# Sixty-four soft experts in passes of eight: pairs of experts on partition halves, a ring of seven weight slots, four experts in column tiles

## The edit

- Two experts form a pair. The first-layer weights of a pair are one transfer onto 128 partitions (64 for each expert, three input features each, 9216 B in a run), the second-layer weights another (six hidden rows of one expert on each partition, 4608 B in a run). The 768 hidden units and 192 features are reordered to suit, in the strides of `dispatch` and of the Gelu.
- The ring has seven pairs (14 experts). Four are loaded while the tokens are made, three more in a block of their own right after it, when the token buffers are free.
- The loop is unrolled into one block without barriers: eight passes of four pairs. In each, the four pairs' products are issued round the four column tiles; first-layer products have K 64 and three parts instead of K 96 and two. Biases come in by a product with a selection of the identity.
- Outputs go from SBUF to SBUF by small transfers on the GpSimd queue while the next pass runs, half of the last pass's on the SyncE queue.
- `dispatch` makes slot inputs by 18 products per image (64 weight columns, 32 moving columns) instead of 6 (96 and 64).
- `combine` is unrolled, without the copies, with the statistics of one pair of tiles behind the addition of the next.

```diff
-WBUF = 8
+RING = 7
+HELD = 4
+PAIRS = NE // 2
+PASSES = PAIRS // 4
+K3 = C // 64
...
-        w1b = se("w1b", [H2 + 1, WBUF, 2, HID])
-        w2b = se("w2b", [128, WBUF, HJ, C])
-
-        def load_first(sp, e, n):
-
-            src = a["w1"][bass.ds(n, 1), :, :].rearrange("e (k p) f -> p (e k) f", k=2)
-            sp.dma_start(w1b[0:H2, e, :, :], src).then_inc(wload[e], 16)
-            sp.dma_start(w1b[H2:H2 + 1, e, 0, :], a["b1"][bass.ds(n, 1), :]).then_inc(wload[e], 16)
-
-        def load_second(sp, e, n):
-
-            src = a["w2"][bass.ds(n, 1), :, :].rearrange("e (j p) c -> p (e j) c", j=HJ)
-            sp.dma_start(w2b[:, e, :, :], src).then_inc(wload2[e], 16)
+        w1a = se("w1a", [128, HELD, K3 * HID])
+        w2a = se("w2a", [128, HELD, 2, HJ * C])
+        late = {}
+
+        def first_weights(n):
+
+            return w1a[:, n % RING, :] if n % RING < HELD else late["w1"][:, n % RING - HELD, :]
+
+        def second_weights(n):
+
+            return w2a[:, n % RING, :, :] if n % RING < HELD else late["w2"][:, n % RING - HELD, :, :]
+
+        def load_first(sp, n):
+
+            src = a["w1"][2 * n:2 * n + 2, :, :].rearrange("e (p k) f -> (e p) (k f)", k=K3)
+            sp.dma_start(first_weights(n), src).then_inc(wload[n % RING], 16)
+
+        def load_second(sp, n):
+
+            src = a["w2"][2 * n:2 * n + 2, :, :].rearrange("e (p j) c -> p e (j c)", j=HJ)
+            sp.dma_start(second_weights(n), src).then_inc(wload2[n % RING], 16)
 
...
         tokens(nc, a, m)
+        late["w1"] = se("w1c", [128, RING - HELD, K3 * HID])
+        late["w2"] = se("w2c", [128, RING - HELD, 2, HJ * C])
+        with nc.Block() as block:
+            @block.sync
+            def _(sp):
+                for n in range(HELD, RING):
+                    load_first(sp, n)
+                    load_second(sp, n)
...
-                for e in range(WBUF):
-                    m["load_first"](sp, e, e)
-                for e in range(WBUF):
-                    m["load_second"](sp, e, e)
+                for n in range(HELD):
+                    m["load_first"](sp, n)
+                for n in range(HELD):
+                    m["load_second"](sp, n)
...
-        xsT = sb("xsT", [H2, 2, NE * B])
-
-        slots = nc.dram_tensor("slots", [NE // 4, 4 * B, C], F32).ap()
+        xsT = sb("xsT", [128, K3, PAIRS, B])
         cT = sb("cT", [NE, B, T])
         slot_factors(nc, m, phi, scale, phin)
         dispatch(nc, m, phin, xsT, cT)
         load_table(nc, TABLE_GELU)
-        experts(nc, m, xsT, slots)
-        combine(nc, m, slots, cT)
+        ys = sb("ys", [NE, B, C])
+        experts(nc, m, xsT, ys)
+        combine(nc, m, ys, cT)
...
-                        dve.tensor_copy(xsT[:, :, :].rearrange("p k (n b) -> p k n b", b=B)[:, :, :, bass.ds(UN * i + u, 1)],
-                                        P[0:H2, 6, 0:2 * NE].rearrange("p (k n a) -> p k n a", k=2, a=1)
+                        dve.tensor_copy(xsT[:, :, :, bass.ds(UN * i + u, 1)].rearrange("p k n a -> p (k n) a"),
+                                        P[:, 6, 0:K3 * PAIRS].rearrange("p (n a) -> p n a", a=1)
...
-                        for k in range(2):
+                        for k in range(K3):
                             for t in range(NT):
-                                mm = pe.matmul(P[0:H2, 6, k * NE:(k + 1) * NE], xn[:, u % 3, t, H2 * k:H2 * k + H2],
-                                               d[:, t, :], start=(t == 0), stop=(t == NT - 1))
+                                for odd in range(2):
+                                    mm = pe.matmul(P[64 * odd:64 * odd + 64, 6, k * PAIRS:(k + 1) * PAIRS],
+                                                   xn[:, u % 3, t, k:C:K3], d[:, t, odd:NE:2],
+                                                   start=(t == 0), stop=(t == NT - 1))
...
-def experts(nc, m, xsT, slots):
...
+def experts(nc, m, xsT, ys):
+    P, ident, b1a, b2a, wload, wload2 = (m[n] for n in "P ident b1a b2a wload wload2".split())
+    first_weights, second_weights = m["first_weights"], m["second_weights"]
     HH = HID // 2
     with ExitStack() as ctx:
         def sb(name, shape, dt=F32):
             return ctx.enter_context(nc.sbuf_tensor(name, shape, dt))
 
+        s = stage(nc, ctx, "exp", "sel h g tr gt y yb st0 st1 last")
+        sel = sb("sel", [NE, 2, 2, 4, 32])
         g = sb("g", [128, 2, HID])
+        gT = sb("gT", [128, 2, HJ, 128])
+        yq = sb("yq", [128, 2, 2, C])
+        def slot(n, odd, r):
+            return 8 * n + 2 * r + odd
+        def store(queue, n, odd, r, done):
+            e = slot(n, odd, r)
+            queue.dma_start(ys[e:e + 1, :, :], yq[32 * r:32 * r + B, n % 2, odd, :]).then_inc(done, 16)
         with nc.Block() as block:
             @block.sync
             def _(sp):
+                for n in range(PASSES - 1):
+                    fresh = range(RING + 4 * n, min(RING + 4 * n + 4, PAIRS))
+                    sp.wait_ge(s["h"], 2 * n + 2)
+                    for pair in fresh:
+                        m["load_first"](sp, pair)
+                    sp.wait_ge(s["y"], 2 * n + 2)
+                    for pair in fresh:
+                        m["load_second"](sp, pair)
+                for odd in range(2):
+                    sp.wait_ge(s["yb"], 2 * PASSES - 1 + odd)
+                    for r in range(0, 2):
+                        store(sp, PASSES - 1, odd, r, s["last"])
+                sp.wait_ge(s["last"], 64)
+            @block.gpsimd
+            def _(pool):
+                for n in range(PASSES):
+                    for odd in range(2):
+                        pool.wait_ge(s["yb"], 2 * n + odd + 1)
+                        for r in range(2 if n == PASSES - 1 else 0, 4):
+                            store(pool, n, odd, r, s[f"st{n % 2}"])
+                pool.wait_ge(s["st0"], 128 * (PASSES // 2))
+                pool.wait_ge(s["st1"], 128 * (PASSES // 2) - 64)
+            @block.scalar
+            def _(act):
+                for n in range(PASSES):
+                    for odd in range(2):
+                        at = 2 * n + odd
+                        if n >= 1:
+                            act.wait_ge(s["tr"], 2 * at - 2)
+                        for c in range(2):
+                            act.wait_ge(s["h"], at + 1)
+                            act.activation(g[:, odd, :].rearrange("p (j n) -> p j n", j=HJ)[:, :, 64 * c:64 * c + 64],
+                                           P[:, 2 * odd + c, 0:HH].rearrange("p (n j) -> p j n", j=HJ),
+                                           ACT.Gelu).then_inc(s["g"], 1)
+            @block.vector
+            def _(dve):
+                def select(n):
+                    if n >= 2:
+                        dve.wait_ge(s["y"], 2 * n - 2)
+                    for odd in range(2):
+                        first = slot(n, odd, 0)
+                        dve.tensor_copy(sel[:, n % 2, odd, :, :],
+                                        ident[0:NE, first:first + 7:2].unsqueeze(2).to_broadcast([NE, 4, 32])
+                                        ).then_inc(s["sel"], 1)
+                select(0)
+                for n in range(PASSES):
+                    if n + 1 < PASSES:
+                        select(n + 1)
+                    for odd in range(2):
+                        at = 2 * n + odd
+                        if n >= 1:
+                            dve.wait_ge(s["y"], at - 1)
+                        for c in range(2):
+                            dve.wait_ge(s["tr"], 2 * at + c + 1)
+                            dve.tensor_copy(gT[:, odd, 3 * c:3 * c + 3, :].rearrange("p j n -> p (j n)"),
+                                            P[:, 4 + c, 0:HH]).then_inc(s["gt"], 1)
+                        dve.wait_ge(s["y"], at + 1)
+                        if n >= 2:
+                            dve.wait_ge(s[f"st{n % 2}"], 128 * (n // 2))
+                        dve.tensor_copy(yq[:, n % 2, odd, :], P[:, 6 + odd, 0:C]).then_inc(s["yb"], 1)
+            @block.tensor
+            def _(pe):
+                def chosen(n, odd):
+                    return sel[:, n % 2, odd, :, :].rearrange("p r c -> p (r c)")
+                def first(n, odd):
+                    at = 2 * n + odd
+                    if n >= 1:
+                        pe.wait_ge(s["g"], 2 * at - 2)
+                    for c in range(2):
+                        o = P[:, 2 * odd + c, 0:HH]
+                        pe.wait_ge(s["sel"], at + 1)
+                        pe.matmul(o, chosen(n, odd), b1a[:, HH * c:HH * c + HH], start=True, stop=False)
+                        rows = slice(64 * odd, 64 * odd + 64)
+                        for k in range(K3):
+                            for r in range(4):
+                                pair = 4 * n + r
+                                if odd == 0 and c == 0 and k == 0:
+                                    pe.wait_ge(wload[pair % RING], 16 * (pair // RING) + 16)
```

(153 more changed lines are left out.)

## The computation

```python
def _L0_ffn_ref(x, phi, scale, w1, b1, w2, b2):   # x (8, 333, 192), w1 (64, 192, 768), w2 (64, 768, 192)
    xn = _l2norm(x, axis=2)
    phin = scale * _l2norm(phi, axis=0)
    logits = jnp.einsum('bmd,dnp->bmnp', xn, phin)
    d = jax.nn.softmax(logits, axis=1)
    c = jax.nn.softmax(logits.reshape(b_, m_, n_ * p_), axis=-1).reshape(b_, m_, n_, p_)
    xs = jnp.einsum('bmd,bmnp->bnpd', xn, d)
    h = jax.nn.gelu(jnp.einsum('bnpd,ndh->bnph', xs, w1) + b1[None, :, None, :], approximate=False)
    ys = jnp.einsum('bnph,nhd->bnpd', h, w2) + b2[None, :, None, :]
    return jnp.einsum('bnpd,bmnp->bmd', ys, c)

h = h + _L0_ffn_ref(_layernorm(h, axis=-1), ...)
```

## Where the time went without the edit

| what | value |
|---|---|
| device time, three runs | 1792.37, 1803.94, 1806.47 us (median 1803.94) |
| span of the profiled execution (no separate time of it is recorded) | 1783.1 us |
| TensorE (PE) busy over the span | 952.8 us (53%) |
| VectorE (DVE) busy | 1033.4 us (58%) |
| ScalarE (ACT) busy | 684.2 us (38%) |
| stage of the experts, in the timeline | about 337 to 632 us |
| store, reload and combination | about 632 to 681 us |
| DMA in 337 to 632 us | 66.28 MB, mean 225 GB/s |
| attention scores in 32-row tiles, L1507, 576 matmuls of 333 columns | 76.2 us busy, mean 518 ns of one |

### Its profile

One profiled execution on the slowest core, in us unless ns is written; L12 is line 12 of the kernel. 1 busy time (PEld: TensorE's weight loads), 2 busy tenths in 40 slices (PEclk: granted clock), 3 DMA queues, 4 the chain that ended last, 5 costly groups with the idle time before them and its releaser, 6 DMA issues. The chain is left out here.

```text
span 1783.1 us, 19166 instructions
## 1 busy us (share of the span) xinstructions
PE 952.8 (53%) x5772; PEld 663.3 (37%) x5772; DVE 1033.4 (58%) x2454; ACT 684.2 (38%) x1196; POOL 51.8 (3%) x64
## 2 busy tenths in 40 slices
PE   2477968877687836841111124444334444313978
PEld 2245546544333425630000023333333333213766
DVE  5354333200000025659989989999699999773211
ACT  1112222100000002334060089999699999101222
POOL 6400000000000000000000000000000000000000
PEclk9989955688888867875555555555555555555989
DMA  9200000299989510000000000000000000001520
GB/s 217 73 1 1 0 1 1 64 252 264 262 236 253 156 18 0 0 1 1 0 0 0 0 1 1 1 1 1 3 1 1 1 1 1 1 0 30 150 72 24
DMA packets 81471, 93.09 MB, mean 52 GB/s; under 512 B 5603, under 2 KB 67101, under 8 KB 81390
## 3 DMA queue, kind: packets, MB, share of 16 engines
q1 hardware_dynamic: 79726, 90.96, 19.8%
q0 software_dynamic: 1664, 1.18, 0.4%
HBM read 89.69 MB, written 2.44 MB: 52 GB/s over the span
## 5 line engine op out<-in xcount | busy, mean ns | idle before, releaser
L1507 PE MATMUL psum<-qk_int 32*111 32x333 bf16 x576 | 76.2, 518 | 468.6 <-DVE smin L1419 162.4
L1507 PEld LDWEIGHTS psum<-qk_int 32*111 32x111 bf16 x576 | 27.0, 164 | 506.3 <-issue 276.5
L1609 DVE SCALAR_TENSOR_TENSOR e<-e,qa,pw 111x333 f32<-111x333 f32 x288 | 145.3, 559 | 3.6 <-ACT e L1697 3.6
L1689 ACT ACTIVATE w<-psum,shc,qa 111x333 uint16<-111x333 f32 x252 | 137.1, 617 | 15.2 <-PE psum L1507 15.2
L1708 ACT ACTIVATE sm<-e,lsum 111x333 uint16<-111x333 f32 x288 | 141.3, 563 | 2.3
L1418 DVE TENSOR_REDUCE smax<-psum 111x1332 f32 x72 | 110.3, 1532 | 12.3 <-PE psum L1507 12.3
L1031 DVE COPY gT<-psum 128x384 f32<-128x384 f32 x32 | 16.3, 552 | 169.1 <-PE psum L1060 169.0
L1419 DVE TENSOR_REDUCE smin<-psum 111x1332 f32 x72 | 110.2, 1531 | 0.0
L1697 ACT ACTIVATE e<-r,qa 111x1332 f32<-111x1332 uint16 x72 | 101.2, 1406 | 11.8 <-DVE r L1598 11.8
L1070 PE MATMUL psum<-w2b,gT 128*32 128x192 f32 x768 | 98.0, 328 | 13.1 <-DVE gT L1031 13.1
L1742 PE MATMUL psum<-ident,sf 111*111 111x111 f16 x864 | 97.4, 302 | 9.2 <-DVE sf L1627 9.2
(11 more groups left out here) (324 smaller groups left out, 1859.2 us busy)
## 6 DMA issues: line engine op xcount, KB each, us to landing
w1b<-in_w SPq DMA_DIRECT2D x64, 576.0 KB
w2b<-in_w SPq DMA_DIRECT2D x64, 576.0 KB, 8.4
r_w<-in_W SPq DMA_DIRECT2D x16, 576.0 KB
out<-r_out SPq DMA_DIRECT2D x8, 249.8 KB
w1b<-in_b SPq DMA_DIRECT2D x64, 3.0 KB
g<-in_x,idx POOLq DMA_INDIRECT x50, 4.9
r_b<-in_B SPq DMA_DIRECT2D x8, 83.2 KB
h<-in_txt SPq DMA_DIRECT2D x4, 115.5 KB
```

Source lines behind the costliest of these rows:

```text
L1507: mm = pe.matmul(P[0:TP, bank + r, 0:T], qi[32 * r:32 * r + 32, u, g, TP * t:TP * t + TP], qi[32 * r:32 * r + 32, u, HG + g, 0:T], start=T ...
L1609: ins = dve.scalar_tensor_tensor(out=e[:, g % 2, hh, :], in0=e[:, g % 2, hh, :], scalar=qa[0:TP, 16:17], in1=pw[:, hh, :], op0=ALU.add, op ...
L1689: ins = act.activation(w[:, g % 2, hh, :], P[0:TP, hh, 0:T], ACT.Identity, bias=shc[:, 4 * g + hh:4 * g + hh + 1], scale=qa[0:TP, 4:5])
```

## Forecast, written ahead of the run

The prediction took weight loads to bound the expert stage, at about 330 GB/s after the change. Gains of 98 (experts) and 25 (combination), less 14 (dispatch) and 4 (extra block), make 105 us: 1699 us, range 1668 to 1768.

## Measured

Change in run time: -6.5%.

The changed kernel takes 1682.01 us (median of 4 runs, 1670.3 to 1688.17) against 1804.39 us before (4 runs): ratio 0.9349, 95% interval 0.9292 to 0.9407. The forecast was 1699 us with a range of 1668 to 1768.

A forecast was written before the change was run, and what follows sets the result against it.

The forecast's parts named there:

- overlapping tiles: Expert stage: weight loads set the pace if TensorE keeps up with 29 us a pass.
- The sum: Whole kernel: 98 + 25 - 14 - 4 = 105 us gained, so 1699 us.
- the experts: Expert stage: ends near 533 instead of 632 us, about 98 us gained.
- the combination: Combination after the experts: loses its DRAM trip and copies; about 24 of 49 us left, 25 gained.
- dispatch: Dispatch: 36 instead of 12 instructions a group, half as wide; +1.7 us for each of eight images, 14 in all.
- a block of loads after the tokens: After the token stage: the extra block costs 4 us.
- The loads' rate: Expert weight loads: 128 partitions and longer runs should hold about 330 GB/s; 59.0 MB take 179 us.
- The start of the loads: Expert stage: loads start when the first hidden layer is done, about 9 us after the stage began.
- the longer end: End of the expert stage: some 8 us of products follow the last weights.
- The deep ring: Weight prefetch: 14 instead of 8 experts fetched ahead, so 50 experts (59.0 MB) stay for the stage.
- Column tiles: Expert products: column tiles expected to overlap at least partly, as row tiles do in a later stage's score products.
- serial tiles: Expert passes if tiles don't overlap: 33 us gives about 1770 us; 38 us, with dispatch tripled, 1826 us.

## Review

### Why the forecast came true, and which of its terms were off

**The main cause.** The kernel got faster because the 64 experts take 199 instead of 294 us, and that took several parts of the change at once. Before, TensorE needed some 30 us of a 36.8 us pass of eight experts and the loads all of it (the DMA engines were busy 98% of it), so speeding up either one alone only uncovers the other. The new kernel with its products put back in the order of one column tile after another took 1788.9 us (stage 299 us, TensorE busy 98% of a 35 us pass). The old kernel with nothing but the products of four experts interleaved over the tiles took 1789.4 us (the loads fill passes of 38 us, with the DMA engines busy 96%). The new kernel with a ring of four pairs instead of seven took 1752.8 us (stage 279 us). All together took 1682. How much the barriers that went and the 128 instead of 96 partitions are worth by themselves was not tested. The forecast argued that with overlapping tiles TensorE needs less time than the loads. At full clock that is so: a pass takes TensorE 19.2 us, and its 9.44 MB take 22.9 us at 413 GB/s.

**The sum** said 105 us to gain: 98 from the experts, 25 from the combination, less 14 for dispatch and 4 for a block of loads after the tokens. The two traces show 94.8, 23.4, 0.5 and 3.5, which make 114 of the 122 us between the medians. So dispatch is the term that was farthest off. The other 8 us are not located.

**The loads' rate** was the largest wrong size inside the experts' term: about 330 GB/s expected, 413 measured. The expectation took the best stretch of the old kernel, 327 GB/s with runs of 768 B. With runs of 768 and 3072 B put back on 128 partitions the kernel took 1712.9 us, the second-layer weights landed at 337 and the first-layer weights at 394 GB/s. So the longer runs paid; the rest of the first-layer weights' gain, from 235 to 394 GB/s at equal runs, came with the 128 partitions, the larger transfers or the missing bias transfers, which no run separates. The 59 MB left for the stage take 143 us at 413, not 179. The Trainium skill, "SBUF — State Buffer", section "Door 1: The DMA port swizzle (why `[64,N]` ≈ `[32,N]`)", says that the rate hangs on how many SBUF ports a transfer's partitions reach and gives 436 GB/s as the asymptote of 128 partitions. The 413 GB/s lie close to it; no run here shows the ports, and why 96 partitions gave 235 GB/s stays open.

**The start of the loads and the clock** were wrong the other way, and hid the first error. 9 us from the stage's begin to the first load were forecast; it was 22.5 us, because the first products ran at a granted clock of 0.50 and no load is issued until they end. Twice more TensorE waited for first-layer weights (3.3 us to 425, 4.3 us to 499), and each time its clock fell to 0.50 and stayed there for the rest of that pass's first products, though TensorE was busy. They then freed their buffers late: the loads ran dry for about 4 us after the first wait (330 GB/s from 435 to 455), and after the second the last pair's weights were asked for at 519 and 529 us only. So the loads took 162 us, from 372 to 534, and 15 us of products followed them where 8 were forecast. The stage was 199 us where 196 were forecast. That the two lie so close is luck: the loads ended 17 us sooner than forecast once they had begun, and the late start and the longer end cost 20.

**The deep ring** was credited in the forecast only with six experts fewer to load. It does more: with a ring of four pairs the kernel took 1752.8 us and the stage 279 us, 79 more, of which 7.1 MB at 413 GB/s are 17. The rest is mostly the clock. Waiting for weights, TensorE falls to half clock, its first products take 20 us instead of 11.5, and the next weights are asked for late. With 12 useless products in each wait that same kernel took 1698.1 us and its stage 216 us, 17 more than with the deep ring. The Trainium skill, "TensorE: Matmul & The Clock Gate", section "HAM oscillation — how this bites in real kernels", describes a matmul kernel that starts each tile cold because it waits for the next operand. This case agrees, with 35.2 us a pass at a mean granted clock of 0.64 against 26.2 us at 1.00.

**Column tiles** overlap, as forecast, though less than four times. A first-layer instruction of 384 columns takes 0.166 us alone and 0.08 in a round of four (0.32 us), about 2 times; 48 second-layer instructions go from 6.13 to 2.16 us, 2.8 times. The Trainium skill, "TensorEngine Tiling (Array Packing)", section "Theoretical Speedup", gives up to 4 times for a dimension of 32. Float32 here stayed below that. The forecast put passes with serial tiles at 33 to 38 us; with the tile order undone they took 35.

**Dispatch** was forecast to pay 14 us and paid 0.5 (86.7 to 87.2 us, from VectorE's first record in it to its first in the experts). The step that failed priced 36 instructions, half as wide, at more time than 12: they take the same 2.14 us. In the trace they go in pairs, one in each of two column tiles, 0.11 us apart. What one of them takes alone was not measured, so whether the overlap or the narrower instructions make up for their number is open.

**The combination** gained 23.4 us where 25 were forecast. The extra block cost about 3.5 us where 4 were. Another 8 of the 12.4 us by which the experts start later come from the token stage, which ended at 101.7 us in the profile before and at 109.7 in the one after. Up to 94 us its last products took 0.85 us each in this execution and 0.49 behind that, though the row of the clock stands at 1.00 for both. In a profile of the old kernel with only the tile order of its experts changed, its token stage untouched, that stage ended at 118.6 us, at a granted clock of 0.50 from 85 us on. So executions of one and the same code differ by more than 8 us there, and these 8 us are not shown to be the change's.

### What to carry to other kernels

Where loads and TensorE need nearly the same time in a loop, neither change alone will show in the time; estimate each engine's pass after the change, and test the parts together before one is dropped. Prefetch depth has to be priced with the clock: behind a wait of a few microseconds the products took 20 instead of 11.5 us here, and those products are what frees the next buffer. For loads, the widest layout with the longest runs that were tried here, 128 partitions and runs of 4608 and 9216 B, gave the highest rate.

### What was not expected of the hardware

- Four float32 instructions of 384 columns, in four column tiles of 64 rows at once, each run at half the speed of one alone (0.32 against 0.166 us): the gain was about 2, not 4. Idle products with 128 weight columns took 0.27 us an instruction for 320 columns, also about twice as long by the column as one with few weight columns alone.
- 24 or 12 products that nobody reads, placed in a wait, brought the following first products from 20 to 11.5 us.
- Once the clock had fallen, the first products did not bring it back: from 428.7 to 445.3 us TensorE was busy throughout and its granted clock stayed at 0.50. It was back at full speed by the second group of transposes, at 450.6 us. Which of the work in between raised it was not tested.
- One core's loads ran at about 413 GB/s for most of 143 us (396 GB/s on average from 372 to 515 us).
